# Two attentions of a perceiver block: results turned by a third DMA transpose, and six context slices in the second attention

### What is the reference?

```python
def _L0_xattn_ref(x, context, Wq, Wk, Wv, Wo, bo):
    q = x @ Wq; k = context @ Wk; v = context @ Wv
    ...
    sim = jnp.einsum('bhid,bhjd->bhij', q, k) * SCALE
    attn = jax.nn.softmax(sim, axis=-1)
    out = jnp.einsum('bhij,bhjd->bhid', attn, v)
    return out @ Wo + bo

def _L1_xattn_ref(x, y, Wq, bq, Wkv, bkv, Wo, bo):
    q = (jnp.einsum('bld,ed->ble', x, Wq) + bq).reshape(b, l, h, dh)
    kv = (jnp.einsum('bmc,ec->bme', y, Wkv) + bkv).reshape(b, m, h, 2 * dh)
    ...
```

### What was edited?

First attention: `u` becomes two bf16 tiles of 128 x 384, written by DVE as high and low parts (one `tensor_scalar`, two `scalar_tensor_tensor`), and SP turns it with a third DMA transpose into `qu`, between the transposes of the high and the low probabilities. PE's two transposes, ACT's two evictions and DVE's two subtractions for each pair, and the PSUM tile `pV`, are gone. In the drain, the order of what is left is changed.

Second attention: POOL takes the low part of a context in six slices (534 columns) instead of four (801), one pair earlier except for the first batch; the two parts of a context are loaded and waited for apart, and context 1 is loaded in the stage before. Before the first pair, four key pieces come ahead of the query projection, three key stacks go out ahead of the queries, and the weights of the next stage are loaded later. The fold of the rows is split in two halves and lands in `pK` instead of `pUF`; the values of a batch's first pair are no longer moved behind the piece.

```diff
 
+                def turn_result(v):
+
+                    sp.wait_ge(u_done, 1 + (v + 1) * 2)
+                    sp.sem_inc(sp_passed, 1)
+                    sp.dma_start_transpose(m.qu[:, :, v // PAIRS, v % PAIRS, :], u[:, v % 2, :]).then_inc(u_in[v % 2], 16)
+
                 sp.wait_ge(split, 1 + NSPLIT0)
                 for n in range(3):
                     load_slice0(sp, d, c0, 1, n)
                 bodies(body)
+                for v in range(LASTS - LAG, LASTS):
+                    turn_result(v)
 
             @block.gpsimd
...
-                    def turn_result(t):
-                        pe.wait_ge(u_done, 1 + (k0 + t + 1) * 2)
-                        pe.wait_ge(ulo_done, 1 + (k0 + t) * 2)
-                        for n in range(2):
-                            pe.transpose(pV[:, n, :], u[:, P * n:P * n + P], m.ident[:, :]).then_inc(ut_done, 1)
-
                     for t in range(T2):
 
                         for half in range(2):
                             scores(t, half)
                         if least <= t - LAG:
                             values(t - LAG)
-                        if t >= least + LAG + 1:
-                            turn_result(t - LAG - 1)
                     if last:
-                        drain(values, turn_result)
+                        drain(values)
...
+                    pe.wait_ge(u_in[p % 2], ((LASTS - PAIRS + p) // 2 + 1) * 16)
                     if p == 0:
                         pe.wait_ge(wv_lo, 2)
...
@@ -575,23 +575,17 @@
                         if p == PAIRS - 1 or t == TT - 1:
                             mm.then_inc(x_mm, 1)
 
-                def drain(values, turn_result):
+                def drain(values):
 
                     heads_out(0)
                     heads_out(1)
                     project_out(0)
                     values(T2 - 2)
-                    turn_result(T2 - 3)
-                    heads_out(2)
-                    project_out(1)
-                    turn_result(T2 - 2)
-                    heads_out(3)
-                    project_out(2)
+                    for p in range(2, 4):
+                        heads_out(p)
+                        project_out(p - 1)
                     values(T2 - 1)
-                    heads_out(4)
-                    project_out(3)
-                    turn_result(T2 - 1)
-                    for p in range(5, PAIRS):
+                    for p in range(4, PAIRS):
                         heads_out(p)
                         project_out(p - 1)
...
@@ -670,18 +652,15 @@
                         dve.reciprocal(rinv[:, r:r + 1], rsum[:, r:r + 1]).then_inc(rinv_done, 1)
                         dve.wait_ge(rinv_done, 1 + k0 + v + 1)
                         dve.wait_ge(av_done, 1 + k0 + v + 1)
-                        dve.wait_ge(ut_done, 1 + (k0 + v) * 2)
-                        dve.tensor_scalar(u[:, 0:DC], pU[:, 0:DC], rinv[:, r:r + 1], None, ALU.mult).then_inc(u_done, 1)
-                        dve.tensor_scalar(u[:, DC:D], pU[:, P:DC], rinv[:, r:r + 1], None, ALU.mult).then_inc(u_done, 1)
-
-                    def evict_low(v):
-
-                        par, p = v // PAIRS, v % PAIRS
-                        ah, al = (m.quA[:, n, bass.ds(b + par, 1), p, :].rearrange("p o r -> p (o r)") for n in (0, 1))
-                        bb = m.quB[64:128, bass.ds(b + par, 1), p, :].rearrange("p o r -> p (o r)")
-                        dve.wait_ge(uhi_done, 1 + (k0 + v + 1) * 2)
-                        dve.tensor_tensor(al, pV[:, 0, :], ah, ALU.subtract).then_inc(ulo_done, 1)
-                        dve.tensor_tensor(bb, pV[64:128, 1, :], bb, ALU.subtract).then_inc(ulo_done, 1)
+                        if k0 + v >= 2:
+                            dve.wait_ge(u_in[v % 2], (k0 + v) // 2 * 16)
+                        n = v % 2
+                        dve.tensor_scalar(u[:, n, 0:DC], pU[:, 0:DC], rinv[:, r:r + 1], None, ALU.mult).then_inc(u_hi, 1)
+                        dve.wait_ge(u_hi, 1 + k0 + v + 1)
+                        dve.scalar_tensor_tensor(u[:, n, DC:2 * P], pU[:, P:DC], rinv[:, r:r + 1], u[:, n, P:DC],
+                                                 ALU.mult, ALU.subtract).then_inc(u_done, 1)
+                        dve.scalar_tensor_tensor(u[:, n, 2 * P:3 * P], pU[:, 0:P], rinv[:, r:r + 1], u[:, n, 0:P],
+                                                 ALU.mult, ALU.subtract).then_inc(u_done, 1)
 
                     for t in range(T2):
                         for half in range(2):
@@ -691,21 +670,11 @@
                                           ALU.mult).then_inc(nmax_done, 1)
...
-                load_context(sp, d, early, 0)
+                for b in range(2):
+                    for part in range(2):
+                        load_context(sp, d, early, b, part)
...
-NSPLIT = 4
+NSPLIT = 6
+THIRD = 534
...
+def load_context(sp, d, c, b, part):
+
+    if b > 0:
+        sp.wait_ge(c.split, 1 + (b - 1) * NSPLIT + 3 * (part + 1))
+        sp.wait_ge(c.cast, 1 + (b - 1) * 4 + 2 * (part + 1))
+    if part == 0:
+        sp.dma_start(c.stA[:, :], d["ctxT"][bass.ds(b, 1), 0:P].rearrange("o p c -> (o p) c")).then_inc(c.a_in, 16)
+    else:
+        for s in (0, 64):
+            sp.dma_start(c.stB[s:s + 64, :], d["ctxT"][bass.ds(b, 1), P:DC].rearrange("o p c -> (o p) c")).then_inc(c.b_in, 16)
+
+
+def context_arrived(eng, c, b, part):
+
+    if part == 0:
+        eng.wait_ge(c.a_in, (b + 1) * 16)
+    else:
+        eng.wait_ge(c.b_in, (b + 1) * 32)
...
-    hi, lo, src = ((o.ah, o.al, c.stA), (o.bh, o.bl, c.stB))[n // 2]
-    s = slice(0, HALF) if n % 2 == 0 else slice(HALF, M)
-    pool.wait_ge(c.cast, 1 + b * 2 + n // 2 + 1)
+    part, third = n // 3, n % 3
+    hi, lo, src = ((o.ah, o.al, c.stA), (o.bh, o.bl, c.stB))[part]
+    s = slice(THIRD * third, min(THIRD * third + THIRD, M))
+    pool.wait_ge(c.cast, 1 + b * 4 + part * 2 + min(third + 1, 2))
     pool.tensor_tensor(lo[:, s], src[:, s], hi[:, s], ALU.subtract).then_inc(c.split, 1)
...
-        pF = pUF[:, 128:128 + KC * NQ].rearrange("p (n i) -> p n i", n=KC)
+        pF = [pK[:, 1 - n, BANK - NQ:BANK] for n in range(KC)]
...
+                        if p == 5 and not first and not last:
+                            load_context(sp, d, c0, b + 2, 0)
...
-                next_context(1)
+                    if not first and not last:
+                        load_context(sp, d, c0, b + 2, 1)
+
                 sp.dma_start(ks[SHIFT:P, :, :].rearrange("p a c -> p (a c)").bitcast(F32), d["x1_ones"]).then_inc(ones_in, 16)
+                stack_keys(0, True, False, range(0, 3))
                 sp.wait_ge(qcl_done, 2 * KC)
-                for j in range(4):
-                    stack_queries(j)
-                    stack_keys(0, True, False, range(j, j + 1))
-                next_context(2)
-                stack_keys(0, True, False, range(4, PAIRS))
-                load_weights(m, d, sp, "a1")
+                stack_queries(0)
+                stack_keys(0, True, False, range(3, 4))
+                stack_queries(1)
+                stack_keys(0, True, False, range(4, 6))
+                stack_queries(2)
+                stack_keys(0, True, False, range(6, PAIRS))
+                stack_queries(3)
+                for part in range(2):
+                    load_context(sp, d, c0, 2, part)
                 for b in range(1, B - 2):
                     stack_keys(b, False, False)
+                    if b == 1:
+                        load_weights(m, d, sp, "a1")
                 for b in (B - 2, B - 1):
                     stack_keys(b, False, True)
...
-                            low_context(pool, c0, b + par + 2, hl[par], t % PAIRS - 3)
+                        s = t % PAIRS - (2 if b + par == 0 else 1)
+                        if not last and 0 <= s < NSPLIT:
+                            low_context(pool, c0, b + par + 2, hl[par], s)
...
-                    def fold_rows(par):
-
-                        pe.wait_ge(u_done, 1 + k0 + (par + 1) * PAIRS)
-                        for n in range(KC):
-                            for a in range(2):
-                                mm = pe.matmul(pF[:, n, :], u[:, par % 2, a, 4 * n:4 * n + 4, :].rearrange("p a c -> p (a c)"), fold,
-                                               start=(a == 0), stop=(a == 1))
+                    def fold_rows(par, n):
+
+                        pe.wait_ge(u_done, 1 + k0 + par * PAIRS + 4 * (n + 1))
+                        if b + par + n < B - 1:
+                            pe.wait_ge(kv_lo, 1 + (b + par + n + 1) * NP + (3 if n else 12))
+                        for a in range(2):
+                            mm = pe.matmul(pF[n], u[:, par % 2, a, 4 * n:4 * n + 4, :].rearrange("p a c -> p (a c)"), fold,
+                                           start=(a == 0), stop=(a == 1))
                         mm.then_inc(f_mm, 1)
...
-                        if least <= t - 3 and (t - 3) % PAIRS == PAIRS - 1:
```

(129 more changed lines are left out.)

51 lines of the change are left out of this document (15 added, 36 removed).

### Where does the old version spend its time?

One profiled execution on the slowest core, in us unless ns is written; L12 is line 12 of the kernel. 1 busy time (PEld: TensorE's weight loads), 2 busy tenths in 40 slices (PEclk: granted clock), 3 DMA queues, 4 the chain that ended last, 5 costly groups with the idle time before them and its releaser, 6 DMA issues. The chain is left out here.

```text
span 1061.5 us, 24969 instructions
## 1 busy us (share of the span) xinstructions
PE 977.0 (92%) x10077; PEld 689.8 (65%) x10077; DVE 644.7 (61%) x1408; ACT 583.4 (55%) x917; POOL 648.5 (61%) x368
## 2 busy tenths in 40 slices
PE   6779999999999999999998887899999999998987
PEld 2247777777777777777557554566666666776564
DVE  4635555555555555553576666677777787865676
ACT  4545555555555555553452525666776776642656
POOL 4247777777778686873131834679878878774000
PEclk9899999999999999999998999999999999999999
DMA  9169999989999999683500219644354352302000
GB/s 322 62 118 178 174 177 172 178 174 172 175 174 184 178 168 170 128 127 57 174 2 2 63 34 213 172 126 116 81 130 122 71 133 56 86 3 85 1 2 20
DMA packets 243841, 126.87 MB, mean 120 GB/s; under 512 B 223200, under 2 KB 224752, under 8 KB 242544
## 3 DMA queue, kind: packets, MB, share of 16 engines
q1 hardware_dynamic: 243728, 125.29, 56.2%
HBM read 48.94 MB, written 0.52 MB: 47 GB/s over the span
## 5 line engine op out<-in xcount | busy, mean ns | idle before, releaser
L433 POOL TENSOR_TENSOR pl<-prob,ph 128x1604 bf16<-128x1604 f32 x64 | 206.7, 3229 | 117.4 <-ACT ph L631 117.4
L1420 POOL TENSOR_TENSOR x_low<-x_prob 128x1024 bf16<-128x1024 f32 (+1 forms) x128 | 198.9, 1575 | 69.9 <-ACT x_prob L1620 66.4
L624 ACT ACTIVATE prob<-pS,nmax 128x1604 f32<-128x1604 f32 x64 | 102.3, 1598 | 200.7 <-DVE nmax L690 200.7
L526 PE MATMUL pU<-ctx_nh,pth 128*128 128x192 bf16 (+1 forms) x832 | 204.8, 246 | 0.0
L526 PE MATMUL pU<-ctx_nh,ptl 128*128 128x192 bf16 (+1 forms) x832 | 204.6, 246 | 0.0
L526 PE MATMUL pU<-ctx_nl,pth 128*128 128x192 bf16 (+1 forms) x832 | 204.5, 246 | 0.0
L498 PE MATMUL pS<-ctx_ah,quA 128*128 128x400 bf16 (+1 forms) x512 | 152.1, 338 | 9.5 <-ACT prob L624 6.1
L664 DVE TENSOR_REDUCE mx<-pS 128x1 f32<-128x802 f32 x128 | 127.2, 994 | 24.7 <-PE pS L506 13.4
L674 DVE TENSOR_SCALAR u<-pU,rinv 128x192 f32<-128x192 f32 x64 | 26.7, 418 | 145.8 <-PE pV L534 140.5
L631 ACT ACTIVATE ph<-prob 128x1604 bf16<-128x1604 f32 x64 | 98.6, 1540 | 5.9
L498 PEld LDWEIGHTS pS<-ctx_ah,quA 128*128 128x128 bf16 x512 | 50.3, 98 | 61.0 <-issue 23.2
(11 more groups left out here) (437 smaller groups left out, 2318.2 us busy)
## 6 DMA issues: line engine op xcount, KB each, us to landing
x_ks<-x_kh SPq DMA_DIRECT2D x128, 100.1 KB, 2.2
stN<-in_ctxn SPq DMA_DIRECT2D x24, 288.0 KB, 3.6
x_ks<-x_kl SPq DMA_DIRECT2D x64, 100.1 KB, 2.2
x_stA<-in_ctxT SPq DMA_DIRECT2D x8, 800.5 KB, 5.7
x_stB<-in_ctxT SPq DMA_DIRECT2D x16, 400.2 KB, 7.5
stA<-in_ctxT SPq DMA_DIRECT2D x8, 400.5 KB, 4.2
stA<-in_ctxT SPq DMA_DIRECT2D x8, 400.0 KB, 4.1
stN<-in_ctxn SPq DMA_DIRECT2D x8, 384.0 KB, 4.0
```

The lines of the kernel that those rows point to most:

```text
L433: pool.tensor_tensor(pl[:, k, 0:M0], prob[:, k, :], ph[:, k, 0:M0], ALU.subtract).then_inc(lo_done, 1)
L526: mm = pe.matmul(pU[:, 0:DC], pr[0:w, k, n, :], cx[0:w, n, :], start=(n == 0 and a == 0), stop=(n == MC - 1 and a == 2))
L624: act.activation(prob[:, k, :].rearrange("p (n c) -> p n c", n=4), banks[:, :, 0:KW], ACT.Exp, bias=nmax[:, k:k + 1], scale=SCALE, accum_o ...
L1420: pool.tensor_tensor(low[:, k, chunks, :], prob[:, k, chunks, :], high_bits(k, chunks), ALU.subtract).then_inc(low_done, 1)
```

### What were the times without the change?

| | before |
|---|---|
| median of 3 runs | 1063.52 us (1063.03 to 1066.39) |
| the profiled execution's own time | 1063.65 us |
| its span in the profile | 1061.5 us |
| PE busy | 977.0 us (92%) |
| DVE / ACT / POOL busy | 644.7 / 583.4 / 648.5 us |
| granted TensorE clock, mean | 0.985 |
| pairs of the first attention | about 58 to 500 us |
| pairs of the second attention | about 657 to 965 us |

### What happened to the run time?

The kernel now needs 2.5% less time.

| | before | after |
|---|---|---|
| median | 1064.1 us (1063.0 to 1066.4) | 1036.95 us (1035.4 to 1040.3) |
| ratio to before | | 0.9748, 95% interval 0.9722 to 0.9774 |
| span in the profile | 1061.5 us | 1035.0 us |

The kernel became 27 us faster. The forecast was 1050 us with a range from 1038 us, so the time lies just under the range, and the gain is twice the forecast one.

The account below looks back on a forecast made before the run. PE was taken to bound the first attention where the change acts. The sum was 1063.5 - 7.6 (first attention) - 3 (second attention's smaller slices) - 3 (its start) = about 1050 us, with a range of 1038 to 1072 us.

Parts of the forecast that it names:

- The gain of the smaller slices: Second attention: POOL's work in pairs with a slice falls from 4.87 to 4.30 us, counted as 3 us over six batches.
- The first attention, 7.6 us expected: First attention: dropping PE's two transposes wins 0.15 us a pair, 9.6 us over 64 pairs, less 2 us for stalls.
- The third transpose's DMA work of 0.56 us a pair: First attention: the added transpose, 3 blocks against the others' 26, costs an estimated 0.56 us more DMA time a pair.
- The way to the other side: First attention: DMA share is real work, 7.04 us a pair during context loads, about 1075 us; chance of slower 0.22.
- The start of the second attention, 3 us expected: Second attention's start, PE busy 14.36 of 20 us: earlier keys and the context loaded ahead win some 3 us.

### Why was the prediction wrong?

The main cause of the outcome. The kernel went from 1064 to 1037 us, and 15.7 us of that lie among the pairs of the second attention, which the forecast put at 3 us; 9.1 us lie in the first attention and 2.2 us between the two. In the second attention a batch takes 34.67 in place of 37.83 us, in five batches. The biggest part is POOL's. It was busy for only 31.3 of 37.8 us, and yet it was the bottleneck in four turns of a batch: two low parts of the probabilities and a slice of 801 context columns repeated every 4.73 us without idle time, while the rest of a pair needs 4.29 us. With slices of 534 columns a turn is 4.31 us. With four big slices put back into the finished kernel a batch took 36.01 us and the kernel 1044.1 us, so the slices' size is worth some 7 of the 15.7 us, if they also start early. The others are the fold of the rows, the orders and the split loads (about 5 us) and a wait of PE for DVE ahead of each batch's first projection piece (0.67 us a batch by the traces, about 3 us; no run put it back alone). The steps, each a run of its own:

| second attention | a batch, us | kernel, us |
|---|---|---|
| before, with or without the new first attention | 37.8 | 1064.6 or 1055.4 |
| six slices, one pair later than in the change, all else old | 36.97 | 1063.6 |
| slices and ACT's casts at the same late place, all else of the change | 35.94 | 1045.8 |
| all of the change | 34.67 | 1037.0 |
| all of the change, but four slices | 36.01 | 1044.1 |

The smaller slices win only together with the earlier start. Six slices fill six pairs. Begun only one pair ahead of the four of before, the last one ends after the next batch's first projection piece wants it, and PE waits 1.2 us in each batch; the change begins them two pairs ahead. On the kernel before, six slices alone moved nothing that can be told (ratio 0.9982, 0.9961 to 1.0004).

Point by point:

- **The gain of the smaller slices, "over six batches I count 3 us": this step failed.** The prediction had 4.87 us of POOL's work in a pair with a slice and 4.30 us with a smaller one. 0.57 us x 4 pairs x 6 batches is 13.7 us, and it wrote 3 us and gave no reason. Both are off. Before, three pairs a batch take POOL's 4.73 us, 1.22 us more than the same three after, and the last pair loses 0.45 us to POOL: some 8 us in five batches. The first slice only fills idle time. With four slices put back the kernel took 7 us more, with six slices one pair late 9 us more; the two do not add.
- **The fold, the orders and PE's wait stood in the sum at nothing, without a reason: this step failed too.** With late slices in both, a batch was 1.03 us shorter with the new fold, orders and split loads, 5 us in the kernel. PE's order alone is 0.26 us a batch (1038.8 against 1037.0 us, no more than the runs scatter). The other 0.8 us isn't settled: the trace of before shows ACT waiting 1.0 us for the fold and then doing both its halves, a piece and a cast of 0.88 us ahead of the exponents that PE waits 0.8 us for, and after the change the fold's copies stand apart from that; no run tested this by itself. The wait for DVE, 0.67 us a batch, is the loosened line that lets a batch's first piece run ahead; it too was not tested by itself.
- **The first attention, 7.6 us expected: the mechanism was right, the number partly luck.** The new first attention alone gave 1055.4 against 1064.6 us. Where no contexts are loaded, all but 0.01 us of the 0.22 us slot of the two transposes is won, 0.21 us a pair and not the 0.15 us counted; the wait for the exponents took nothing. 60 spacings of pairs held such a slot, 12.6 us. But late pairs took back 5.9 us and not 2 us, so that 6.8 us are left among the pairs. Two errors of opposite sign cancelled. Another 1.1 us came behind the pairs, where the transposes were also taken out, and 1.2 us ahead of them, which nothing here explains: 9.1 us.
- **The third transpose's DMA work of 0.56 us a pair** was sized well: without loads the DMA time of a pair rose from 0.73 x 6.67 = 4.87 us to 0.84 x 6.46 = 5.43 us. What was missed is SP, which issues all DMAs. One issue of 3 blocks holds its queue for 1.6 us (median), as long as one of 13 blocks.
- **The way to the other side**, the DMA share as real work and 1075 us, did not come: the share passed 1 while the rate rose from 176 to 192 GB/s. It was nearer than it looked, though: with the small transpose of `u` issued a second time a pair took 7.71 us and the kernel 1100.9 us, at a DMA share of 0.95. SP's queue had almost no gap left there (7.31 of 7.82 us); whether its own work or the room behind it filled it is open.
- **The start of the second attention, 3 us expected**, gave 2.2 us ahead of the first pair, and 0.4 us went back in its first batch (46.2 us before, 46.6 us after). The new first attention alone already showed 0.8 of the 2.2 us and the same 46.6 us. What the new start wins in its first two pairs is lost at the third, which takes 15.58 us in place of 10.64 us: ACT stands idle for 8.7 us there ahead of its cast of a context, and PE for 8.9 us behind it.
- **The range** ended at 1038 us. The slices alone, at 7 in place of 3 us, would have left the kernel inside it, at about 1046 us; it took the terms put at nothing and the 1.5 us more of the first attention to bring it to 1037 us.

### What carries over to other kernels?

Compare the work of an engine with the period in the very iterations that carry its extra piece, not its busy share over the stage: 83% busy hid four turns in eight in which it had no idle time. Price every edit of a change, the loosened waits too: here they and the new orders were worth as much as the part that was counted. When side work is cut into more, smaller pieces, it also ends later; look up who waits for the last piece, and start it earlier by as much. Before adding a small DMA, count the issuing engine's time for it as well as the bytes.

### What did the runs show of the hardware?

The issue of a DMA transpose held SP's queue for about 1.5 us at both sizes seen here: medians of 1.50 us for 13 blocks (`ptl`) and 1.61 us for 3 (`qu`), and landing after 3.9 and 3.7 us. A second small one right behind the first took 1.26 us. All transposes here are issued from SP. The Trainium skill, page "DMA: Bandwidth & Descriptors", section "DMA Transpose (X-bar)", has the plain transpose issued from Sync or Scalar only; no run here moved one to ACT.

The busy share of the DMA engines does not follow the bytes. It read 0.97 at 176 GB/s, 1.01 at 192 GB/s, and 0.95 at 176 GB/s with a transpose more.
